# Moving transfers in a feed-forward and convolution kernel: earlier weight blocks, spread stores, eight residual buffers

### What does this kernel compute?

```python
# layer 0: xn -> scan -> ssm_out, then the feed-forward block
fn = _ln(ssm_out, g_ffn, b_ffn).reshape(b, s, d * d)
h = jax.nn.gelu(fn @ W1 + bb1, approximate=False)
y = (h @ W2 + bb2).reshape(b, s, d, d)
x1 = ssm_out + y
# layer 1, on x1, channels = 1024
t = jnp.einsum('oc,bchw->bohw', Wt, x1)
p = jnp.einsum('oc,bchw->bohw', Wp, x1)
g = jnp.einsum('oc,bchw->bohw', Wg, x1)
y = _rbf_kernel(t, p, g)
z = jnp.einsum('oc,bchw->bohw', Wz, y)
mu = jnp.mean(z, axis=(1, 2, 3), keepdims=True)
var = jnp.mean((z - mu) ** 2, axis=(1, 2, 3), keepdims=True)
zn = (z - mu) * jax.lax.rsqrt(var + EPS)
zn = zn * gn_w[None, :, None, None] + gn_b[None, :, None, None]
return zn + x1
```

### Which lines change?

1. Fourteen of the fifty item positions move from units 33 to 46 (pass P6) to 49 to 62 (pass P5).
2. The loads of weight blocks 3 and 2 are issued as soon as the last left operands that lie in their buffers are split, instead of after the whole product.
3. The eight stores of batch 1's x1 are no longer issued together before weight block 4, but one behind every fourth block (6, 10, ..., 34).
4. Batch 0's residual has eight buffers instead of two. They are loaded one by one along batch 0's z, and batch 1's residual two by two behind them; GpSimd waits for them four at a time.

```diff
@@ -67,7 +67,7 @@
 Z_SLAB = 3 * OT
 ITEM_ORDER = (P1, P2, P6, P4, P5, P7, P3)
 ITEMS = UNITS1 + ST
-ITEM_AT = [*range(9, 15), *range(17, 31), *range(33, 47), *range(64, 80)]
+ITEM_AT = [*range(9, 15), *range(17, 31), *range(49, 63), *range(64, 80)]
 WL_RING = 4
 PASS_POSTS = (P6, P5, P3, P7, P4)
 
@@ -187,7 +187,7 @@
     y_hi = [at(f"y_hi{i}", o * K, [P, OT, S], F32R) for i, o in enumerate((104, 48))]
     y_lo = [at(f"y_lo{i}", o * K, [P, OT, S], F32R) for i, o in enumerate((120, 64))]
     xz = [[at(f"xz{b}{i}", (o + 4 * i) * K, [P, ED]) for i in range(ST)] for b, o in enumerate((0, 136))]
-    zr = [at(f"zr{i}", (168 + 4 * i) * K, [P, ED]) for i in range(2)]
+    zr = [at(f"zr{i}", o * K, [P, ED]) for i, o in enumerate((168, 172, 176, 180, 96, 100, 184, 196))]
     xres = [at(f"xres{i}", (104 + 4 * i) * K, [P, ED]) for i in range(ST)]
 
     o = 200 * K
@@ -674,35 +674,40 @@
                 sp.dma_start(out[b, c * P:(c + 1) * P, :], xz[b][c][:]).then_inc(sem["out_done"], 16)
 
             def z_back(c):
-                if c >= 2:
-                    name, v = added(0, c - 2)
-                    sp.wait_ge(sem[name], v)
-                sp.dma_start(zr[c % 2][:], x_mid[0][c]).then_inc(zr_in[c % 2], 16)
-
-            sp.wait_ge(sem["f2_done"], ST * UNITS2)
-            for n in range(2, WL_RING):
+                sp.dma_start(zr[c][:], x_mid[0][c]).then_inc(zr_in[c // SH], 16)
+
+            def x_back(c):
+                sp.dma_start(xres[c][:], x_mid[1][c]).then_inc(sem["xr_in"], 16)
+
+
+            for n, u in ((3, UNITS2 - 3), (2, UNITS2 - 1)):
+                sp.wait_ge(sem["h2l_ready"], u + 1)
                 load_wl(n)
             sp.wait_ge(sem["spilled2"], 16 * ST)
-            for st in range(ST):
-                sp.wait_ge(sem["f2_added"], f2_sum(PRODUCTS - 1, st))
-                sp.dma_start(x_mid[1][st], acc[1][:, st, :]).then_inc(sem["spilled2"], 16)
             for n in range(WL_RING, B * (UNITS1 + ST)):
                 if n - WL_RING < B * UNITS1:
                     sp.wait_ge(sem["l1_done"], n - WL_RING + 1)
                 else:
                     sp.wait_ge(sem["z_done"], 2 * (n - WL_RING + 1 - B * UNITS1))
                 load_wl(n)
-                if n == B * UNITS1 + ST + 3:
-                    for c in range(2):
-                        z_back(c)
-            sp.wait_ge(sem["z_done"], 2 * ST)
-            sp.wait_ge(sem["spilled2"], 2 * 16 * ST)
-            for st in range(ST):
-                sp.dma_start(xres[st][:], x_mid[1][st]).then_inc(sem["xr_in"], 16)
+
+                for st in range(ST):
+                    if n == WL_RING + 2 + 4 * st:
+                        sp.wait_ge(sem["f2_added"], f2_sum(PRODUCTS - 1, st))
+                        sp.dma_start(x_mid[1][st], acc[1][:, st, :]).then_inc(sem["spilled2"], 16)
+                j = n - B * UNITS1 - WL_RING
+                if j == 0:
+                    sp.wait_ge(sem["s3_ready"], B)
+                elif j == ST - 1:
+                    sp.wait_ge(sem["z_done"], 2 * ST)
+                    sp.wait_ge(sem["spilled2"], 2 * 16 * ST)
+                if 0 <= j < ST:
+                    z_back(j)
+                if ST - 1 <= j < ST + 3:
+                    for c in (2 * (j - ST + 1), 2 * (j - ST + 1) + 1):
+                        x_back(c)
             for c in range(ST):
                 z_out(0, c)
-                if c + 2 < ST:
-                    z_back(c + 2)
             for c in range(ST):
                 z_out(1, c)
             sp.wait_ge(sem["out_done"], 16 * ST * B)
@@ -797,8 +802,8 @@
             z_inv_std(0)
             for c in range(ST):
                 pool.wait_ge(sem["zn_ready"], c + 1)
-                pool.wait_ge(zr_in[c % 2], 16 * (c // 2 + 1))
-                nc.gpsimd.tensor_tensor(xz[0][c][:], xz[0][c][:], zr[c % 2][:], ALU.add).then_inc(sem["add_pool"], 1)
+                pool.wait_ge(zr_in[c // SH], 16 * SH)
+                nc.gpsimd.tensor_tensor(xz[0][c][:], xz[0][c][:], zr[c][:], ALU.add).then_inc(sem["add_pool"], 1)
             z_inv_std(1)
 
         @block.scalar
```

### What does the profiler show before the change?

One profiled execution on the slowest core, in us unless ns is written; L12 is line 12 of the kernel. 1 busy time (PEld: TensorE's weight loads), 2 busy tenths in 40 slices (PEclk: granted clock), 3 DMA queues, 4 the chain that ended last, 5 costly groups with the idle time before them and its releaser, 6 DMA issues.

```text
span 1705.1 us, 19910 instructions
## 1 busy us (share of the span) xinstructions
PE 1614.9 (95%) x7324; PEld 1326.8 (78%) x7324; DVE 1140.3 (67%) x1604; ACT 662.3 (39%) x1002; POOL 143.4 (8%) x141
## 2 busy tenths in 40 slices
PE   4599999999999999999999999999999899999992
PEld 2487878888888888888888888888888778888882
DVE  4988757777987777765668874655577534764623
ACT  4385643366543334343343332333323221230343
POOL 2300000020000000002221123200000000000013
PEclk9899999999999999999999999999999999999996
DMA  6234437732386677787889986689788455556357
GB/s 264 99 112 149 166 114 231 232 112 67 138 310 238 232 260 262 248 303 266 283 299 343 361 301 191 195 277 340 223 282 304 172 201 197 189 194 197 115 187 290
DMA packets 137073, 381.29 MB, mean 224 GB/s; under 512 B 14608, under 2 KB 31248, under 8 KB 136976
## 3 DMA queue, kind: packets, MB, share of 16 engines
q1 hardware_dynamic: 136448, 380.01, 64.9%
q10 hardware_dynamic: 528, 0.00, 0.0%
HBM read 269.72 MB, written 110.23 MB: 223 GB/s over the span
## 4 chain that ended last, share of the span: by engine, by line
PE 79%; DVE 9%; DMA 6%; ACT 2%; issue 2%; SPq 1%; POOL 1%; DVEq 0%; ACTq 0%; POOLq 0%
PE A L1644 18%; PE A L1646 18%; PE A L1645 18%; PE C L1644 8%; PE C L1646 8%; PE C L1645 8%; DMA split<-item 3%; DVE st L1115 1%; DMA zr<-x_mid 1%; DVE hs L1181 1%; PE C L1669 1%; DVE hr_l L1266 1%; DVE wr_l L1256 1%; DMA wl<-split 1%; PE C L1662 1%
## 5 line engine op out<-in xcount | busy, mean ns | idle before, releaser
L1644 PE MATMUL A<-act_h,wr_h 128*128 128x512 f32 x788 | 310.4, 394 | 6.2 <-DVE stage L1351 2.9
L1646 PE MATMUL A<-act_h,wr_l 128*128 128x512 f32 x788 | 307.6, 390 | 0.0
L1645 PE MATMUL A<-act_l,wr_h 128*128 128x512 f32 x788 | 307.3, 390 | 0.0
L820 ACT ACTIVATE wr_h<-raw 128x512 fp32r<-128x512 f32 x216 | 135.5, 629 | 221.0 <-PE A L1646 140.5
L833 ACT ACTIVATE w_h<-wq 128x512 fp32r<-128x512 f32 x112 | 70.7, 631 | 332.9 <-PE C L1646 252.1
L1256 DVE TENSOR_TENSOR wr_l<-raw,wr_h 128x512 fp32r<-128x512 f32 x216 | 148.2, 687 | 68.1 <-ACT wr_h L820 66.7
L1263 DVE TENSOR_TENSOR w_l<-wq,w_h 128x512 fp32r<-128x512 f32 x112 | 77.8, 694 | 151.3 <-ACT w_h L833 151.1
L1644 PEld LDWEIGHTS A<-act_h,wr_h 128*128 128x128 f32 x788 | 148.3, 188 | 39.3 <-DVE stage L1351 3.3
L1644 PE MATMUL A<-w_h,hr_h 128*128 128x512 f32 x448 | 174.5, 390 | 2.1 <-DVE acc L1452 1.1
L1645 PE MATMUL A<-w_l,hr_h 128*128 128x512 f32 x448 | 174.3, 389 | 0.0
L1646 PE MATMUL A<-w_h,hr_l 128*128 128x512 f32 x448 | 174.3, 389 | 0.0
(11 more groups left out here) (216 smaller groups left out, 2662.9 us busy)
## 6 DMA issues: line engine op xcount, KB each, us to landing
h_raw<-left SPq DMA_DIRECT2D x112, 512.0 KB, 5.7
wq<-w SPq DMA_DIRECT2D x224, 256.0 KB, 3.7
wl<-split SPq DMA_DIRECT2D x100, 512.0 KB, 3.5
raw<-slabs SPq DMA_DIRECT2D x80, 512.0 KB, 4.3
left<-stage SPq DMA_DIRECT2D x58, 512.0 KB, 3.8
split<-item SPq DMA_DIRECT2D x50, 512.0 KB, 5.8
a<-left SPq DMA_DIRECT2D x32, 512.0 KB, 7.3
left<-a SPq DMA_DIRECT2D x32, 512.0 KB, 6.8
```

The lines of the kernel that those rows point to most:

```text
L820: nc.scalar.activation(wr_h[:, g % RING, :], source1(b, q, p), ACT.Copy).then_inc(sem["w1h_ready"], 1)
L1644: nc.tensor.matmul(dst, hi, rhs_hi, start=first, stop=False, skip_group_check=onto)
L1645: nc.tensor.matmul(dst, hi, rhs_lo, start=False, stop=False, skip_group_check=onto)
L1646: return nc.tensor.matmul(dst, lo, rhs_hi, start=False, stop=last, skip_group_check=onto)
```

### How long did it take before?

| | before |
|---|---|
| median time of 3 runs | 1709.82 us |
| profiled execution: time | 1706.88 us |
| profiled execution: span | 1705.1 us |
| TensorE matmul busy (PE) | 1614.9 us, 95% |
| VectorE busy (DVE) | 1140.3 us, 67% |
| ScalarE busy (ACT) | 662.3 us, 39% |
| GpSimd busy (POOL) | 143.4 us, 8% |
| mean granted TensorE clock | 0.984 |
| DMA mean | 224 GB/s |

### What was predicted before the run?

The prediction took TensorE to be the bound nearly everywhere, except at two places in series. Its terms, 8.3 + 12.0 + 0.7 = 21.0 us, taken from 1709.8 gave 1688.8 us, range 1685.5 to 1693.5.

### Faster or slower?

The edit saved 1.3% of the run time.

The kernel after takes 1686.67 us (median of 4 runs, 1684.70 to 1688.94) against 1709.29 us before (4 runs, 1706.49 to 1711.35). The ratio is 0.9869, 95% interval 0.9848 to 0.9891: faster by 1.3%, or 22.6 us. The profiled execution took 1684.70 us, with a span of 1682.9 us.

A forecast was written before the change was run, and what follows sets the result against it.

The forecast's parts named there:

- the tail: At the kernel's end, batch 1's inverse root waits behind batch 0's residual adds on GpSimd; eight buffers gain 12.0 us.
- the seam: Between second feed-forward product and convolution, the fifth weight block waits behind eight stores; asking earlier regains all 8.3 us.
- the rest: The last normalise, add and store (1689.7 to 1705.1) were to keep their length, bound by ScalarE and stores.
- The moved splits: Fourteen splits leave the full stretch 970 to 1010 for the slack one behind it: 0 to 2 us, counted 0.7.
- The way to be slower: Splits' 512 KB stores delay left operand loads over 2 us a unit, TensorE starves: about 1745 us; slower 0.02.

### Why was the prediction right?

It forecast 1688.8 us in a range of 1685.5 to 1693.5; the time is 1686.67 us. The main cause of the gain is the tail, with the seam second, and both came in at the forecast size. For the seam that is in part luck, as shown below.

**The tail, forecast 12.0 us: measured 11.95 us.** The argument was that batch 1's inverse root stood behind batch 0's eight residual adds in GpSimd's program, and those waited for two buffers. Before, the root began 12.0 us after its variance was ready; after, it begins 0.1 us after it, and the interval between the two inverse roots fell from 54.07 to 42.12 us. With the eight buffers and their early loads alone, put into the kernel before, the kernel took 1695.67 us against 1710.13 us. The forecast that the adds would end about 10 us before the variance is borne out (1656.16 against 1666.90), and so is the one that the rest would keep its length (15.96 against 15.92 us).

The prediction named only the root as what the late adds held. They held more. With the root alone moved forward, still two buffers, the kernel took 1710.47 us against 1710.35 us. The root was 12 us earlier, but VectorE now ran beside GpSimd's late adds, so that batch 1's last add came 20.2 us behind the root and not 11.8 us, and the output stores of batch 1 still stood behind the last late add and its store in the one sync queue. What mattered is that the residual adds of batch 0 finish early; the prediction had this cure and so the right sum. Its reason for the late adds, that they wait one by one for two buffers, covers the smaller part: of GpSimd's 24.9 us of waits for residual loads, 19.3 us went to the third load, which the one queue issued behind batch 1's eight residual loads. The change took away both causes at once, and which of them was needed isn't shown.

**The seam, forecast 8.3 us: measured 8.51 us.** The argument was that the fifth weight block waited behind the stores of batch 1's x1, 4 MB. The forecast counted missing matmuls (37 of 178 at 40/178 us each) rather than idle time alone, and that is why it included the low clock: the wait was 6.6 us, and the other 1.9 us went at the granted clock of 0.50. Both figures come from one and the same trace of the kernel before, and there the agreement is in part luck: in two other kernels with the same wait of 6.6 us the part up to the first root took 0.2 and 1.3 us longer still, so that the seam cost 8.5 to 9.8 us. With the seam's edits alone the kernel took 1701.18 us against 1710.13 us. The reason needs one correction: being ahead of the block was not enough. With the eight stores together again ahead of it, but free to start as each tile of the product is added, TensorE did not wait. With the same order and the stores held until the whole product was done, it waited 3.6 us and the piece up to the first root grew by 6.4 us. With the stores spread and the two blocks asked for late as before, there was again no wait. Either early start or spreading cures it, so the two edits at the seam don't add up.

**The moved splits, forecast 0 to 2 us, counted 0.7: measured 0.97 us in the pair of traces.** With the positions alone put back, the second product took only 0.39 us more; over nine traces the kernels with the old positions average 609.81 us for it and those with the new ones 608.48. In the stretch from 970 to 1010 us TensorE lost 0.1 to 1.7 us in the five traces with the old positions and nothing in the four with the new ones. The direction agrees, the size is not settled better than that, and it can't be seen in the measured times. The prediction did not name the price on VectorE: twelve of the fourteen moved subtractions now run beside GpSimd's adds and take up to 1.78 us instead of 0.69 us, about 13 us of busy time in all. It cost no time, as TensorE didn't wait for it.

**The way to be slower** was that the fourteen splits' stores would starve TensorE in their new place. The DMA share there did rise from 0.63 to 0.90, and TensorE stayed busy 40.00 of 40 us in the two new stretches.

The terms that the change touches add up to 21.5 us by the traces against 21.0 forecast. The remaining 0.7 us of the spans' difference lie ahead of the second product, where the programs do the same; this part moved by up to 5.6 us between traces.

### What carries over to other kernels?

Look in the tail for a tiny operation that stands behind bulk work in its engine's program, but check by what else that bulk work is awaited, and which engine it slows: here moving the one operation forward gave nothing, and letting the bulk work finish early gave 12 us. A burst of stores ahead of an urgent load in one queue costs by its place and its start time together; letting the burst start with the first finished tile, or giving it out along the next stage, is each enough. Count lost matmuls rather than idle time when sizing a stall, since the clock's recovery is part of it.

### What did the runs show of the hardware?

The stall's price beyond its length: TensorE was idle for 6.6 us at the seam of the kernel before, and the granted clock fell to 0.50 (1.2 GHz) in it and stayed there for some microseconds of matmuls. Its stretches of 3 us:

```profile
1357.00:1360.00 3.00, 1.86 (x9) 1.21 (x7) 1.99 (x3) 1.40 (x3) 0.00 (x0) 1.00 1.03 422
1360.00:1363.00 3.00, 0.00 (x0) 0.00 (x0) 1.99 (x3) 0.01 (x1) 0.00 (x0) 0.86 1.03 421
1363.00:1366.00 3.00, 0.52 (x1) 0.50 (x2) 0.00 (x0) 0.00 (x0) 0.00 (x0) 0.50 1.12 403
1366.00:1369.00 3.00, 3.00 (x8) 2.34 (x7) 0.00 (x0) 0.00 (x0) 0.00 (x0) 0.50 0.78 315
1369.00:1372.00 3.00, 3.00 (x15) 2.46 (x14) 0.00 (x0) 0.60 (x1) 0.00 (x0) 1.00 0.24 53
```

TensorE counts as fully busy from 1366 to 1369, and the row counts 8 matmuls where the next one, at the full clock, counts 15. What the stall cost beyond its own length is the growth of the part from the convolution to the first root over 278.96 us, which it takes without a stall, less the wait. It was not fixed: 1.9, 3.2 and 2.2 us behind three waits of 6.6 us, and 3.0 us behind one of 3.6 us. It goes with the time that TensorE was busy at 0.50 before the clock rose again, 3.5, 6.2, 3.9 and 5.7 us in the same order: the extra is about half of it each time.

A VectorE operation on 128x8 elements took 0.23 us when GpSimd was idle, and 2.30 and 2.26 us beside GpSimd's 128x1024 adds of about 2.3 us each. VectorE's own 128x1024 adds there took up to 3.38 us instead of 1.22. The moved 128x512 subtractions took 1.78 us at most beside GpSimd's 128x512 adds of 1.67 us, instead of 0.69 us. Not every operation is slowed: in the kernel before, one on 128x1 elements that reads its input from PSUM ran inside a GpSimd add of 2.34 us and took 0.16 us. The Trainium skill, "SBUF — State Buffer", section "SBUF: two separate sides", says that the port pair shared by VectorE and GpSimd is an exclusive lock, held for the whole instruction, and that VectorE needs it in a two-port mode, or for two SBUF inputs while GpSimd reads SBUF. The adds and subtractions have two such inputs, and their lengths in these traces agree with that; whether the 128x8 operations ran in a two-port mode isn't shown.

The eight final output stores (4.19 MB) of the kernel after moved 407 GB/s from 1673 to 1678 us. The Trainium skill, "DMA: Bandwidth & Descriptors", section "Where 436 GB/s comes from", says that the HBM side binds transfers between HBM and SBUF at about 358 GB/s, while one of 16 MB reached 425. These stores, of a program on one core, ran above the first of these figures, so it was no limit here.
